# Attention heads with weight conversion on the side: VectorE's second halves of the weights take their places between the four large row maxima of a head

## What was changed

VectorE's four `split_lo` of a head leave the loop over the small maxima and go into the loop over the large ones, one behind each. Nothing else changes: the same instructions run, on the same data, with the same semaphores.

```diff
                             row_max((n + 1, h1), k + QT // 2, (l + 1) // 2 % 2)
                             if k == 3:
                                 make_rows(n + 1, h1, (l + 1) % NL)
+                    for k in range(QT // 2):
+                        if more2:
+                            row_max((n + 2, h2), k, (l + 2) // 2 % 2)
                         if back:
                             split_lo(n - 1, 1 - b, k, to)
-                    if more2:
-                        for k in range(QT // 2):
-                            row_max((n + 2, h2), k, (l + 2) // 2 % 2)
                 if tail:
                     for k in range(4):
                         split_lo(HEADS - 1, 1, k, 2)
```

## The computation

```python
xn = layernorm(x)
# attention
scores = einsum('bqhd,bkhd->bhqk', q, k) / sqrt(32) + slope[h] * (pos_k - pos_q)
attn   = softmax(where(pos_k <= pos_q, scores, -1e9))
s      = einsum('bhqk,bkhd->bqhd', attn, v).reshape(b, s, d) @ out_w.T + out_b
# experts: for each of the 32
h   = silu(xn @ w_gate[e]) * (xn @ w_up[e])
acc = acc + (h @ w_down[e]) * weight_of_token[e]
out = x + s * silu(acc)
```

## The kernel as it stood

| what | value |
|---|---|
| time, median of 3 runs | 1414.63 us (1413.36 to 1420.67) |
| profiled execution | 1419.13 us, span 1417.4 us |
| PE busy over the span | 1187.6 us (84%) |
| DVE busy over the span | 852.8 us (60%) |
| ACT busy over the span | 698.9 us (49%) |
| 500 to 600 us, in the heads: PE, DVE, ACT busy | 77.59, 76.81, 72.08 us |
| 500 to 600 us: DMA share, rate | 0.79, 231 GB/s |
| 300 to 690 us: VectorE's maxima wait for scores (L1212 on PE L676) | 73.2 us, 81 times |
| 300 to 690 us: TensorE's scores wait for maxima (L676 on DVE L1212) | 78.8 us, 79 times |

### Its profile

How to read it: one execution, slowest core, us unless ns; L and a number is a source line. 1 busy time by engine, 2 the same in 40 slices (tenths; PEclk the granted TensorE clock), 3 DMA queues, 4 the chain that set the end, 5 groups by cost and what they waited for, 6 DMA issues and landing times.

```text
span 1417.4 us, 33065 instructions
## 1 busy us (share of the span) xinstructions
PE 1187.6 (84%) x8838; PEld 680.7 (48%) x8839; DVE 852.8 (60%) x2162; ACT 698.9 (49%) x1253; POOL 632.7 (45%) x544
## 2 busy tenths in 40 slices
PE   3478995878777777778799999999999999999455
PEld 2343442445444444444455555555555555555222
DVE  5569013687777878778455555555555555455578
ACT  2444510667677767777544444444444444444121
POOL 2335460275666000001166666666666666575100
PEclk9999997898999999999999999999999999999888
DMA  7266303378687787887588889898998888886586
GB/s 234 87 207 206 104 30 100 100 232 231 201 248 226 230 243 215 238 234 232 204 202 204 215 211 213 222 223 188 223 222 214 210 209 215 171 148 118 143 224 204
DMA packets 160994, 275.78 MB, mean 195 GB/s; under 512 B 22593, under 2 KB 89537, under 8 KB 156737
## 3 DMA queue, kind: packets, MB, share of 16 engines
q1 hardware_dynamic: 121024, 191.36, 42.9%
q0 software_dynamic: 39936, 84.05, 29.9%
HBM read 164.74 MB, written 110.40 MB: 194 GB/s over the span
## 4 chain that ended last, share of the span: by engine, by line
PE 41%; DMA 4%; SPq 3%; issue 2%; DVE 1%; POOL 0%; ACT 0%; DVEq 0%; ACTq 0%; POOLq 0%
PE bank L622 29%; PE bank L763 6%; PE bank L795 2%; PE bank L796 2%; PE bank L782 2%; DMA y_sum<-scratch,row_idx 2%; SPq L553 1%; DMA scratch<-y_sum 1%; DMA scratch<-x_parts,tok_idx 1%; SPq L562 1%; SPq L558 0%; DVE scratch L1366 0%; DVE scratch L1363 0%; DVE scratch L1359 0%; SPq L554 0%
## 5 line engine op out<-in xcount | busy, mean ns | idle before, releaser
L622 PE MATMUL bank<-xT_all,scratch 128*128 x2400 | 471.4, 338 | 7.5 <-SPq L525 4.6
L1494 POOL DMA_INDIRECT y_sum<-scratch,row_idx x160 | 253.9, 1587 | 168.4 <-DVE scratch L1311 100.9
L622 PEld LDWEIGHTS bank<-xT_all,scratch 128*128 128x128 f16 x2400 | 223.7, 98 | 136.7 <-issue 15.2
L1212 DVE CUSTOM_DVE_ANT_0 scratch<-bank,scratch 128x1024 f32<-128x1024 f32 (+7 forms) x256 | 193.1, 755 | 102.9 <-PE bank L676 101.3
L913 ACT ACTIVATE scratch<-bank,k_bias 128x1024 f32<-128x1024 f32 (+7 forms) x256 | 187.5, 738 | 60.0 <-PE bank L700 54.1
L1485 POOL DMA_INDIRECT scratch<-x_parts,tok_idx x160 | 160.0, 1000 | 114.1 <-PE bank L763 42.3
L718 PE MATMUL bank<-scratch 128*64 128x128 f32 (+3 forms) x960 | 202.6, 444 | 1.8 <-ACT scratch L913 1.7
L1289 DVE SCALAR_TENSOR_TENSOR scratch<-scratch,bank 128x192 f32<-128x192 f32 x160 | 56.6, 354 | 240.7 <-ACT scratch L963 240.7
L958 ACT ACTIVATE scratch<-bank 128x1024 f16<-128x1024 f16 x160 | 163.7, 1024 | 50.8 <-PE bank L763 47.5
L1467 POOL DMA_INDIRECT slot_list<-o_all x128 | 130.3, 1018 | 51.7 <-issue 34.6
L963 ACT ACTIVATE scratch<-bank 128x192 f32<-128x192 f32 x160 | 53.0, 331 | 151.7 <-PE bank L622 151.6
(11 more groups left out here) (162 smaller groups left out, 1663.5 us busy)
## 6 DMA issues: line engine op xcount, KB each, us to landing
w_parts<-xT_all SPq DMA_DIRECT2D x29, 1280.0 KB, 5.8
xT_all<-w_parts SPq DMA_DIRECT2D x29, 768.0 KB
xT_all<-w_parts SPq DMA_DIRECT2D x29, 512.0 KB
wT<-in_L_ffn_w_gate_dram SPq DMA_DIRECT2D x32, 384.0 KB
wT<-in_L_ffn_w_up_dram SPq DMA_DIRECT2D x32, 384.0 KB
y_sum<-scratch SPq DMA_DIRECT2D x4, 2176.0 KB, 16.5
qk_parts<-scratch SPq DMA_DIRECT2D x64, 128.0 KB, 1.8
wT<-in_L_ffn_w_down_dram SPq DMA_DIRECT2D x32, 256.0 KB
```

What stands on the lines that cost most here:

```text
L622: ins = pe.matmul(o, aT(i), b(j), start=first and k == 0, stop=last and k == 2, **kw)
L1212: dve.tensor_tensor_reduce(tb[:, at_:at_ + keys], s_[:, 0:keys], alibi[hh][:, S - keys:S], -1.0 / SS, 3.0e38, ALU.add, ALU.min, mn[:, i:i ...
L1494: pool.indirect_dma_start(y_sum[b % 2], bass.IndirectOffsetOnAxis(ap=row_idx[:, b:b + 1].bitcast(U32), axis=0), ysb[b % 4], None, compute_ ...
```

## Timing with the edit

Run time went up by 6.8%.

| | before | after |
|---|---|---|
| time, median of 4 runs | 1416.1 us (1413.36 to 1420.67) | 1511.22 us (1509.85 to 1521.01) |
| ratio | | 1.0683 (1.0629 to 1.0737) |
| span of the profiled execution | 1417.4 us | 1510.0 us |
| 300 to 680 us, in the heads: PE, DVE, ACT busy | 298.02, 293.13, 270.27 us | 274.71, 243.73, 220.23 us |
| 300 to 680 us: granted clock of TensorE | 0.95 | 0.82 |

The change made the kernel 6.8% slower, some 95 us. The engines are busy for about as long in all (VectorE 852.8 us before, 860.9 after), but over a longer stage of the heads: from ScalarE's first `split_hi` to its last, 425 us became 522 us.

The account below looks back on a forecast made before the run. VectorE was taken to set the pace before; the new cycle of 6.7 + 1.4 + 1.0 + 5.3 = 14.4 us a head, 0.9 above about 13.5, added 27 us over some 30 heads. Forecast 1441 us, range 1412 to 1472.

Parts of the forecast that it names:

- VectorE sets the pace and idles between the large maxima: In the heads: VectorE takes 13.3 us a head and waits 0.82, 0.76 and 0.71 us for scores between large maxima.
- 0.7 us a head from the order alone: VectorE in the heads: first large maximum 0.9 us earlier, large maxima losing some 0.2 us, so 0.7 us gained a head.
- The ring of buffers turns the gain into a wait: Slot handover in the heads: 3.2 us remain for transfers of 6.7 us, so ScalarE stalls about 3.5 us.
- The transfers from the end of the last piece to ScalarE's next start, 6.7 us: DMA between last split_lo and next split_hi: store 5.8 us, gate weights queued behind it, 6.7 us in all.
- From ScalarE's first half to VectorE's last piece, 7.7 us: Rest of the new head cycle after the transfers: 1.4 us on ScalarE, 1.0 for TensorE, 5.3 for maxima one to three.
- 1.4 us for `split_hi` and the exponential: ScalarE's part of the new head cycle, following the transfers: 1.4 us.
- TensorE's 1.0 us: TensorE's part of the new head cycle, between ScalarE's exponential and the maxima: 1.0 us.
- The 5.3 us for maxima one to three with their pieces: VectorE's part of the new head cycle: large maxima one to three with their waits and split_lo pieces, 5.3 us.
- The sum: New head cycle of 14.4 us against a mean of about 13.5: 0.9 us more, 27 us over some 30 heads.
- The way to the other side: In the heads: transfers land sooner or ScalarE's stall is absorbed, 0.7 us a head kept, 1395 us; faster by over 0.5%: 0.15.

## Looking back

### Why the prediction was right in its direction and wrong in its size

The prediction was 1441 us, in a range of 1412 to 1472; the time was 1511.22 us. The main cause of the outcome is the handover of a weight slot and a raw buffer to the DMA: the last of VectorE's four pieces, which releases both, moved from ahead of the large maxima to behind the fourth, and then ScalarE's next first half waited for the store and reload, 117.2 us in all over 29 heads. Giving that release late in the old order of VectorE alone made 1416.5 us into 1496.4 us (one run). Part of the loss is TensorE's half clock, which the wait brings about: when TensorE wrote one block of its transposed scores sixteen times over while it would have stood idle, the wait stayed and 35 us came back (1511.2 to 1476.4 us).

- **VectorE sets the pace and idles between the large maxima: right.** The moved pieces do fill those waits. With the last two of the four pieces behind the first two large maxima, and the other two left behind the small ones, a head took 12.9 us in the mean instead of 13.75, and the kernel 1397.3 us, 1.5% less than before. The forecast had 0.7 us a head from the order alone. Of the 0.8 measured, only about 0.4 show at equal clock: ten of the 29 heads before ran at a mean clock of 0.78 to 0.88 and took 13.95 to 15.4 us, the other nineteen ran at full clock and took 13.35 us in the mean; with two pieces moved all 29 ran at full clock. So the size came out near by some luck.
- **The ring of buffers turns the gain into a wait: right in kind.** ScalarE was expected to stall for 3.5 us a head, waiting for the store and the reload behind it, and stalled for 4.0.
- **The transfers from the end of the last piece to ScalarE's next start, 6.7 us: too short by 0.5 to 0.7.** The store leaves 0.2 us behind the last piece, and from its issue to ScalarE's start it is 7.0 to 7.2 us in all but the first and the last head (502.61 to 509.80, 519.72 to 526.94, 535.95 to 543.14 us of the trace after). The store's landing, 5.8 us, was read rightly from the profile before; what was estimated without a row was the reload behind it.
- **From ScalarE's first half to VectorE's last piece, 7.7 us: the term that was mis-sized, and the step that failed.** It is 9.7 to 9.9 us in most heads after, and 9.7 in the mean. Of its three parts, 1.4 us for `split_hi` and the exponential was right (1.48, 543.14 to 544.62). TensorE's 1.0 us was 2.4 us, from its first product behind the exponential to the second large maximum (544.62 to 547.00), and 1.4 us at full clock with the idle time filled. The 5.3 us for maxima one to three with their pieces were 6.0 us (547.00 to 553.01); at full clock they were 5.0 us, and 5.6 in every other head, where the last piece took 1.27 instead of 0.69 us, for a cause that stays open. In all the way is 7.9 to 8.4 us at full clock, so 0.2 to 0.7 us were missing in the sum; the rest, 1.5 us a head in the mean, is the half clock, which the sum had at no place: it had 1.0 us for TensorE, although it forecast that ScalarE, and TensorE behind it, would stand idle for some 3.5 us in every head. The kernel before had the warning in it, in its ten heads below full clock.
- **The sum.** Expected were 6.7 and 7.7 us, 14.4 us a head; measured were about 7.35 and 9.7, 17.05 us a head in the mean (271.02 to 765.70 us of ScalarE's first halves, 29 heads). The mean head before was 13.75 us (272.79 to 671.62 us, 29 heads) and not 13.5, which is near a head at full clock (13.35); that error went the other way. So it is 3.3 us for each of 29 heads, 96 us, where 27 us had been forecast. A difference between two nearly equal periods takes the whole error of both: 2.65 us wrong in 17 was a factor of three and a half in the result.
- **The way to the other side**, that transfers land sooner and the gain is kept at 1395 us, did not come about. It is what the kernel did when the store was left out, 1400.2 us, and when only two of the four pieces were moved, 1397.3 us.

On the clock, the Trainium skill, in TensorE: Matmul & The Clock Gate, Part 1, says that the array's clock is gated to half when TensorE has been idle and that activity releases it. This trace agrees: 1.00 falls to 0.50 behind 3.93 us of idle time (540.7 to 544.6 us) and is back by 551 us. Here the fall recurs in nearly every head, and keeping the clock up was worth 35 us of 1511, 2.3%.

How the loss divides into these 35 us and the remaining 58 us (1476.4 against 1418.7 us for the kernel before, measured beside it) is known only with the sixteen repeats in place, which themselves use TensorE. In the first head, where nothing waits yet, they cost 2.0 us (14.57 us, against 12.58 in the kernel after), so a little of the 58 us is theirs; what they cost in the others was not tried.

### What to carry to other kernels

Before an instruction is moved into an engine's idle time, look for what its end releases. Here the work was free of cost where it was put, and its signal was not: measure the slack of each buffer it hands on (here 10.1 us, of which the transfers needed 7.4), and move only as much as leaves that slack. Here two pieces of four came near to it: a wait of 0.7 us a head was left, and the kernel was 1.5% faster. And when the sum forecasts a new idle stretch of TensorE that recurs in each round, take the durations behind it from rows at half clock. Take the mean period from the whole stage, too, and not from a typical round: 13.75 against 13.5 us was a quarter of a microsecond in a difference of 3.3.

### What the runs showed of the hardware

More matmuls made the kernel faster. When TensorE, while it would have waited for the exponential, wrote one block of transposed scores eight times instead of once, the clock over 300 to 680 us was 0.93 and the time 1487.9 us; with sixteen times it was 1.00 and 1476.4 us, against 0.82 and 1511.2 us with one.

The length of the idle stretch alone does not say in these traces whether the clock falls. With eight repeats, one of 2.37 us (up to 547.53) was followed by 0.50 and one of 2.27 us (up to 597.02) by 1.00 through the whole head. In the kernel before, one of 2.11 us (up to 524.67) was followed by 0.50 and one of 2.05 us (up to 607.52) by 1.00. With sixteen repeats TensorE waited at most 0.91 us for the exponential in the heads between 292 and 726 us, and none of those heads was below 1.00.
